# A four-layer graph stack: weights in 512-byte rows, selection constants built on chip, key spread in halves, other engine orders

**Profile.** How to read it: one execution, slowest core, us unless ns; L and a number is a source line. 1 busy time by engine, 2 the same in 40 slices (tenths; PEclk the granted TensorE clock), 3 DMA queues, 4 the chain that set the end, 5 groups by cost and what they waited for, 6 DMA issues and landing times.

```text
span 262.8 us, 5343 instructions; the slowest of 8 cores (261.3 to 262.8 us)
## 1 busy us (share of the span) xinstructions
PE 235.7 (90%) x1658; PEld 157.9 (60%) x1658; DVE 219.0 (83%) x487; ACT 204.2 (78%) x537; POOL 142.1 (54%) x155
## 2 busy tenths in 40 slices
PE   6499779798799998999999979999999899999791
PEld 2387346587576786779697556664555355545440
DVE  1118999999999999999997988886586789878975
ACT  1325999799999998999996797958787667766650
POOL 4006199989675579986567746167643532114010
PEclk9558999999999999999999999999999999999998
DMA  5995000000000000000000000000000000000022
GB/s 95 208 279 171 4 1 0 2 0 2 2 1 2 0 1 2 1 2 0 4 0 0 4 0 2 0 2 0 1 4 0 1 2 0 0 2 0 9 76 80
DMA packets 7534, 6.33 MB, mean 24 GB/s; under 512 B 337, under 2 KB 6865, under 8 KB 7506
## 3 DMA queue, kind: packets, MB, share of 16 engines
q1 hardware_dynamic: 5394, 4.94, 7.8%
q10 hardware_dynamic: 2112, 1.05, 1.3%
HBM read 4.94 MB, written 1.05 MB: 23 GB/s over the span
## 4 chain that ended last, share of the span: by engine, by line
PE 43%; POOL 17%; DVE 14%; issue 11%; ACT 9%; DMA 4%; DVEq 1%; SPq 0%; POOLq 0%; ACTq 0%
PE banks L486 9%; PE banks L488 8%; PE banks L487 8%; PE banks L626 4%; DMA fc_sb<-in_fc 4%; ACT prob L872 3%; PE banks L734 3%; PE banks L721 3%; POOL ln_rstd_t L1032 2%; DVE negmax L1263 2%; POOL prob L1077 2%; PE banks L700 2%; POOL diff_t L1104 2%; POOL l_mask_t L1060 2%; POOL diff_t L1111 2%
## 5 line engine op out<-in xcount | busy, mean ns | idle before, releaser
L872 ACT ACTIVATE prob<-prob,negmax 128x128 f32<-128x128 f32 x128 | 49.4, 394 | 0.9 <-DVE negmax L1266 0.9
L1077 POOL TENSOR_TENSOR prob<-prob,rowinv 128x512 f32<-128x512 f32 x31 | 32.8, 1079 | 8.3 <-DVE rowinv L1281 8.1
L626 PE MATMUL banks<-u_t,probT 128*128 128x128 f32 x256 | 31.3, 277 | 1.4 <-DVE probT L1287 1.4
L626 PEld LDWEIGHTS banks<-u_t,probT 128*128 128x128 f32 x256 | 29.9, 192 | 2.6 <-DVE probT L1287 1.8
L872 ACT ACTIVATION_READ_ACCUMULATOR prob<-prob,negmax 128x1 f32 x128 | 24.8, 194 | 0.0
L1124 POOL TENSOR_TENSOR hs_lo<-hs,hs_hi 128x512 f16<-128x512 f32 x8 | 10.0, 1246 | 24.8 <-ACT hs_hi L990 12.0
L488 PE MATMUL banks<-hs_hi,whh_lo 128*128 128x512 f16 x60 | 22.7, 379 | 0.0
L487 PE MATMUL banks<-hs_lo,whh_hi 128*128 128x512 f16 x60 | 22.7, 379 | 0.0
L488 PE MATMUL banks<-agg_hi_t,wih_lo 128*128 128x512 f16 x60 | 22.7, 379 | 0.0
L487 PE MATMUL banks<-agg_lo_t,wih_hi 128*128 128x512 f16 x60 | 22.7, 379 | 0.0
L486 PE MATMUL banks<-hs_hi,whh_hi 128*128 128x512 f16 x60 | 22.7, 379 | 0.0
(11 more groups left out here) (199 smaller groups left out, 676.1 us busy)
## 6 DMA issues: line engine op xcount, KB each, us to landing
xw<-in_x SPq DMA_DIRECT2D x4, 256.0 KB, 8.8
fc_sb<-in_fc SPq DMA_DIRECT2D x2, 512.0 KB, 9.6
adj_in<-in_adj SPq DMA_DIRECT2D x4, 256.0 KB, 9.7
out<-xw ACTq DMA_DIRECT2D x4, 256.0 KB, 2.4
weight_sb<-in_weight SPq DMA_DIRECT2D x1, 589.0 KB, 9.8
gru_sb<-in_gru SPq DMA_DIRECT2D x1, 512.0 KB, 9.2
k_rows<-in_q_select SPq DMA_DIRECT2D x1, 256.0 KB, 8.8
fcb_sb_kq<-in_fcb SPq DMA_DIRECT2D x1, 128.0 KB, 9.7
```

The source lines that it names most:

```text
L626: last = mm(bank_of(st)[:, 0:D], probT[:, b % RPT, cols(h)], u_t[:, b % RU, cols(h)], start=(h == 0), stop=(h == HEADS - 1))
L872: a.activation(prob[:, b % RP, cols(h)], prob[:, b % RP, cols(h)], ACT.Exp, bias=negmax[:, b % RP, h:h + 1], accum_out=rowsum[:, b % RP, h ...
L1077: p.tensor_tensor(four(prob[:, b % RP, c]), four(prob[:, b % RP, c]), rowinv[:, b % RP, 4 * half:4 * half + 4].unsqueeze(2) .broadcast_to( ...
```

**Old kernel.**

| | before |
|---|---|
| median of 3 runs | 264.17 us (263.91 to 287.14) |
| profiled execution, its own time | 264.59 us |
| span of the profiled core | 262.8 us |
| TensorE busy | 235.7 us (90%) |
| VectorE busy | 219.0 us (83%) |
| ScalarE busy | 204.2 us (78%) |
| GpSimd busy | 142.1 us (54%) |
| DMA | 6.33 MB in 7534 packets |
| fc_sb load, issue to landing | 9.6 us, 512 KB, twice |
| selection loads (q_select, k_select) and fcb | 256, 128 and 128 KB; 8.8, 10.8 and 9.7 us |

**Computes.**

```python
h = relu(layernorm(x)); x = x + L0(h)  # 8-head graph attention, leaky 0.01, sigmoid at the end
h = relu(layernorm(x)); x = x + L1(h)  # 1-head graph attention, leaky 0.2
h = relu(layernorm(x)); x = x + L2(h)  # (1+eps)h + adj h, then a two-layer MLP, hidden 256
h = relu(layernorm(x)); x = x + L3(h)  # 5 steps of a gated recurrent unit, below

# L0
feat = (h @ fc_w + fc_b) per head; q = feat @ q_w + q_b; k = feat @ k_w + k_b
attn = softmax(leaky_relu(q + k.T + (1 - adj) * -1e9))
out = sigmoid(concat(attn @ feat) @ fp_w + fp_b + h)
# L3
for l in range(5):
    agg = adj.T @ (h @ weight[l])
    gi, gh = agg @ w_ih.T + b_ih, h @ w_hh.T + b_hh
    r, z = sigmoid(i_r + h_r), sigmoid(i_z + h_z)
    n = tanh(i_n + r * h_n)
    h = (1 - z) * n + z * h
```

**Patch.** The two halves of the folded weights (fc) and the recurrent weights are stored in DRAM as one 128x128 block after the other, so each partition reads rows of 512 bytes. The three constant loads are gone: ScalarE copies the selection rows out of the first pack, and places the bias columns in a tile that GpSimd has set to zero. KB, which spreads the key over the heads, is two steps of four heads, and VectorE takes one of the eight. The first six recurrent steps use tanh. The recurrent steps have another order of groups, and all four engines have other orders and banks; the warm-up products read a tile of their own, and three more stand before the last outputs.

```diff
-GRU_GROUPS = (0, 0, 1, 0, 1, 2, 3, 0, 1, 2, 3, 0, 1, 2, 3, 1, 2, 3, 2, 3)
+GRU_GROUPS = (0, 0, 1, 0, 1, 2, 3, 0, 2, 3, 1, 2, 3, 0, 2, 3, 1, 2, 3, 1)
-SIGMOID_FROM = 0
-WARM_UP = 12
+SIGMOID_FROM = 6
+WARM_UP = (12,3)
...
     "tensor": """
-        PH@0 HT:0,0@0 PQ@1 PB@2 KQ:0@0 PG:0@1 PG:1@2 S:0@4,5 S:1@6,7 PO@3 PS@2 S:2@6,7 S:3@4,5 HT:0,1@1 U:0@0,6
...
+        PH:0@0 PQ@0 HT:0,0@1 PG:0@2 PG:1@3 PB@4 KQ:0@1 U:0@0,3 U:1@2,0 PS@1 S:0@4,5 S:1@6,7 HT:0,1@3 PO@2 PW:0@0
...
-        XT:0@7 GU:17@1 T:18@0 GH:18@6 AG:18@1 XT:1@0 T:19@3 GR:18@2 AG:19@7 GI:18@3 GU:18@2 GR:19@6 GH:19@7 GI:19@2
-        GU:19@6 XT:2@7 XT:3@6
...
+        AG:18@4 GH:18@2 GH:19@5 AG:19@3 GR:18@6 GR:19@4 GI:18@6 GI:19@7 GU:18@4 GU:19@6 XT:0@7 PH:1@5 XT:1@7 XT:2@6
+        XT:3@5
...
     "scalar": """
-        LA:0,0 HT:0,0 PQ PF PB KQ:0 PG:0 PG:1 LA:0,1 LK:0 LK:1 E:0 PS PO HT:0,1 U:0,0 E:1 LK:2 KQ:1 PW:0 PT:0,1 PW:1
...
+        PX PK:0 LA:0,0 PF HT:0,0 PK:1 PQ PG:0 PG:1 PL:0 PB PL:1 KQ:0 U:0,0 LA:0,1 U:1,0 U:1,1 PS HT:0,1 LK:0 LK:1 PO
...
     "gpsimd": """
...
+        DF:5 DF:7 HW:7 LO:7 HW:10 LO:11 ZD:13 HW:14 DF:15 DF:17 HW:17 HW:19
...
     "vector": """
...
-        XT:0 XT:1 GM:18 AG:19 GI:18 DF:18 GM:19 GI:19 HW:18 DF:19 ZD:19 HW:19 XT:2 XT:3
...
+        LO:16 GM:17 GI:17 AG:18 AG:19 GM:18 ZD:17 GM:19 GI:18 GI:19 DF:18 DF:19 ZD:18 ZD:19 XT:0 HW:18 XT:1 XT:2 XT:3
...
-                sp.dma_start(fc_sb[:, 0], fc_pack[:, 0]).then_inc(fc_loaded.sem, 16)
-                sp.dma_start(fcb_sb_kq[:, :, :], fcb_pack).then_inc(fcb_loaded.sem, 16)
+                sp.dma_start(fc_sb[:, 0], fc_pack[0].rearrange("h p d -> p h d")).then_inc(fc_loaded.sem, 16)
                 sp.dma_start(row_sb[:, :], row_pack).then_inc(row_loaded.sem, 16)
                 load_adj(0)
-                sp.dma_start(k_rows[Q_ROWS:], q_select).then_inc(const_loaded.sem, 16)
-                sp.dma_start(q_rows[0:Q_ROWS], k_select).then_inc(const_loaded.sem, 16)
-                sp.dma_start(fc_sb[:, 1], fc_pack[:, 1]).then_inc(fp_loaded.sem, 16)
+                sp.dma_start(fc_sb[:, 1], fc_pack[1].rearrange("h p d -> p h d")).then_inc(fp_loaded.sem, 16)
...
-                sp.dma_start(gru_sb[:, :], gru_pack).then_inc(gru_loaded.sem, 16)
+                sp.dma_start(gru_sb[:, :].rearrange("p (l d) -> p l d", d=D), gru_pack.rearrange("l p d -> p l d")).then_inc(gru_loaded.sem, 16)
...
-                        for _ in range(WARM_UP):
-                            last = mm(bank_of(st)[:, :], wk_hi[:, 0:128], wk_hi[:, 0:W4], start=True, stop=True)
+                        for free in bank_free(st):
+                            pe.wait_ge(*free)
+                        for _ in range(WARM_UP[st[1]]):
+                            last = mm(bank_of(st)[:, :], zeros[:, 0:128], zeros[:, :], start=True, stop=True)
...
-                        pe.wait_ge(*fcb_loaded.at(0))
+                        pe.wait_ge(*fcb_placed.at(1))
...
-                        pe.wait_ge(*k_block.at(g))
-                        pe.wait_ge(*const_loaded.at(1))
+                        pe.wait_ge(*const_set.at(g % 2))
                         for half in range(2):
+                            pe.wait_ge(*k_block.at(g, half))
...
+                    elif kind == "PX":
+                        act.wait_ge(*first_loaded.at(0))
+                        act.wait_ge(*zeroed.at(5))
+                        a.activation(fcb_k[:, 0:Q_ROWS].rearrange("p (half j h) -> p half j h", j=GB, h=HEADS),
+                                     fcb_sb.unsqueeze(1).unsqueeze(1).broadcast_to([128, 2, GB, HEADS]), ACT.Copy)\
+                            .then_inc(fcb_placed.sem, 1)
+                        a.activation(q_places(fcb_q), fcb_sb.unsqueeze(1).broadcast_to([128, 2, HEADS]), ACT.Copy)\
+                            .then_inc(fcb_placed.sem, 1)
+                    elif kind == "PK":
+
+                        act.wait_ge(*first_loaded.at(0))
+                        a.activation(k_rows[Q_ROWS:, st[1]],
+                                     row_head[Q_ROWS:].unsqueeze(2).broadcast_to([128 - Q_ROWS, HEADS, N]), ACT.Copy)
+                        a.activation(four(q_rows[0:Q_ROWS, st[1]]),
+                                     row_graph[0:Q_ROWS].unsqueeze(2).broadcast_to([Q_ROWS, GB, N]), ACT.Copy)\
+                            .then_inc(const_set.sem("scalar"), 1)
...
-                        p.tensor_tensor(k_rows[0:Q_ROWS, g % 2], k_t[:, :].unsqueeze(1).broadcast_to([Q_ROWS, HEADS, N]),
-                                        row_head[0:Q_ROWS].unsqueeze(2).broadcast_to([Q_ROWS, HEADS, N]), ALU.mult)\
-                            .then_inc(k_block.sem, 1)
+                        p.tensor_tensor(k_rows[0:Q_ROWS, g % 2, heads], k_t[:, :].unsqueeze(1).broadcast_to([Q_ROWS, 4, N]),
+                                        row_head[0:Q_ROWS, heads].unsqueeze(2).broadcast_to([Q_ROWS, 4, N]), ALU.mult)\
+                            .then_inc(k_block.sem("gpsimd"), 1)
```

More of the change, by code:

```diff
@@ L22 @@
 AT_ROW_HEAD = AT_FCB + HEADS
-FIRST_COLS = AT_ROW_HEAD + HEADS
+AT_ROW_GRAPH = AT_ROW_HEAD + HEADS
+FIRST_COLS = AT_ROW_GRAPH + GB
 AT_L1W, AT_L1WT, AT_L1A = 0, 128, 256
@@ new lines @@
+        PW:1@5 PT:2@2,3 O:1@7 S:7@4,5 U:4@2,6 O:2@3 PT:3@7,0 ADJ:1@1 ADJ:2@2 ADJ:3@6 U:5@3,0 O:3@7 U:6@3,1 S:8@4,5
+        PT:4@0,2 PW:2@6 U:7@1,2 PT:5@0,7 S:9@4,5 O:4@0 O:5@3 S:10@4,5 HT:0,3@7 U:8@6,0 PW:3@1 PW:4@2 HT:1,0@0 PT:6@6,7
+        KQ:3@4 PT:7@0,1 D1:0@7 O:6@6 PT:8@0,2 O:7@3 S:11@0,1 S:12@4,5 V1:0@7 U:9@6,3 PT:9@2,0 O:8@1 PT1:0@7 S:13@4,5
+        U:10@0,2 O:9@3 PT:10@1,7 O1:0@6 S:14@4,5 U:11@7,0 U:12@1,2 PT:11@7,0 O:10@6 U:13@7,4 U:14@6,3 O:11@0 HT:1,1@2
+        Z:0@1 U:15@0,7 S:15@4,5 D1:1@2 V1:1@1 H:0@4,2 PT:12@5,4 Y:0@2 PT1:1@4 O:12@5 O1:1@1 PT:13@6,4 HT:1,2@3
@@ new lines @@
+        PT:14@2,1 O:13@6 HT3:0@4 D1:2@3 O:14@4 PT:15@5,3 Z:1@2 O:15@5 V1:2@4 PT1:2@5 H:1@2,4 O1:2@5 AG:0@2 Y:1@4
+        HT:1,3@5 GU:0@3 GH:0@2 D1:3@5 GR:0@4 Z:2@5 GI:0@2 V1:3@4 H:2@5,2 PT1:3@3 HT3:1@6 Y:2@2 O1:3@3 T:1@4 GH:1@2
+        GH:2@5 AG:1@3 AG:2@4 GR:1@6 GR:2@4 GI:1@5 GI:2@6 Z:3@7 GU:1@4 GU:2@6 H:3@7,4 HT3:2@6 Y:3@7 T:3@6 T:4@4 GH:3@5
+        AG:3@2 GH:4@3 AG:4@4 GR:3@7 GR:4@2 GI:3@7 HT3:3@3 GI:4@6 GU:3@2 GU:4@7 AG:5@2 AG:6@3 GH:5@6 GR:5@4 GR:6@5
+        T:7@4 GI:5@7 GU:5@6 GH:6@3 GI:6@7 AG:7@2 GU:6@4 GR:7@3 GI:7@2 GU:7@4 GH:7@5 T:8@7 GH:8@4 T:9@3 T:10@6 AG:8@7
@@ new lines @@
+        GH:9@5 AG:9@3 GR:8@2 GR:9@7 AG:10@6 GI:8@2 GI:9@7 GU:8@4 GU:9@7 GH:10@5 GU:10@4 GR:10@7 GI:10@6 T:11@2 GH:11@3
+        T:12@4 T:13@5 AG:11@2 GH:12@6 AG:12@4 GR:11@7 GI:11@2 GU:11@5 AG:13@3 GR:12@4 GI:12@2 GU:12@5 GU:13@4 GI:13@5
+        T:14@3 GH:13@2 GH:14@6 AG:14@7 GR:13@3 GR:14@4 T:15@3 T:16@7 GI:14@2 GU:14@5 AG:15@6 AG:16@7 GH:15@4 GH:16@2
+        GR:15@3 GR:16@5 GI:15@3 GU:15@4 GI:16@3 T:17@5 GU:16@4 AG:17@3 GH:17@5 GR:17@2 GI:17@3 T:18@4 GU:17@7 T:19@6
+        AG:18@4 GH:18@2 GH:19@5 AG:19@3 GR:18@6 GR:19@4 GI:18@6 GI:19@7 GU:18@4 GU:19@6 XT:0@7 PH:1@5 XT:1@7 XT:2@6
@@ new lines @@
+        U:5,0 E:5 X1:0 U:6,1 LK:6 PT:4,0 PW:2 LK:7 E:6 E:7 U:7,0 HT:0,3 E:8 HT:1,0 PW:3 PW:4 LK:9 PT:6,0 KQ:3 LK:10
+        PT:7,0 E:9 E:10 X1:1 E1:0 V1:0 PT:9,1 LK:11 PT1:0 E:11 PT:10,0 U:10,0 LK:12 LK:13 U:11,0 U:11,1 E:12 LK:14
+        LA:2,0 E:13 HT:1,1 Z:0 E:14 X1:2 H:0 E1:1 PT:12,0 LK:15 PT1:1 V1:1 U:14,0 U:14,1 E:15 HT:1,2 PT:14,0 PT:14,1
+        PL:2 HT3:0 N:0 U:15,0 LA:2,1 I:0 PT:15,0 PI U:15,1 Z:1 E1:2 X1:3 V1:2 PT1:2 H:1 AG:0 HT:1,3 GU:0 LA:2,2 GH:0
+        GR:0 Z:2 E1:3 GN:0 H:2 HT3:1 V1:3 PT1:3 I:1 N:1 T:1 AG:1 AG:2 GH:1 GH:2 GR:1 LA:2,3 GR:2 GN:1 Z:3 GN:2 GU:1
@@ new lines @@
+        GU:2 H:3 HT3:2 HI:1 HI:2 T:3 T:4 AG:3 AG:4 GH:3 N:2 GR:3 GH:4 GR:4 I:2 N:3 GN:3 GU:3 HT3:3 I:3 AG:5 AG:6 HI:3
+        GN:4 GU:4 GR:5 GR:6 T:7 GN:5 GU:5 AG:7 GN:6 GU:6 HI:5 GU:7 GR:7 T:8 T:9 AG:8 GN:7 AG:9 T:10 GR:8 GR:9 HI:7
+        GN:8 GN:9 AG:10 GU:8 GU:9 HI:8 HI:9 GR:10 GU:10 T:11 T:12 AG:11 GN:10 AG:12 T:13 GR:11 GN:11 GU:11 AG:13 GR:12
+        HI:10 HI:11 GU:12 GN:12 T:14 GU:13 AG:14 GR:13 GR:14 T:15 T:16 GN:13 GN:14 AG:15 AG:16 GU:14 GR:15 GR:16 HI:14
+        GN:15 GU:15 T:17 GN:16 AG:17 GU:16 HI:15 T:18 GR:17 T:19 AG:18 AG:19 GN:17 GR:18 GU:17 GR:19 GN:18 GN:19 GU:18
@@ L117 @@
+        GU:19 XT:0 XT:1 XT:2 XT:3
     """,
     "gpsimd": """
[L119 to L122, removed]
@@ L123 @@
-        AL:3 LN:1,3 XL:2 LN:2,2 LN:3,1 LA:3,1 DF:1 J:1 LN:2,3 XL:3 LN:3,2 J:2 LN:3,3 LA:3,3 DF:3 ZD:3 LO:3 DF:4 ZD:4
-        HW:4 LO:5 ZD:6 LO:6 HW:7 ZD:8 HW:8 DF:9 DF:10 HW:10 HW:12 LO:13 HW:14 DF:16 HW:16 ZD:18
+        PC LN:0,0 AM:0 LN:0,1 PL:0 KB:0,0 LN:0,2 XB:0 LN:0,3 NM:0,0 KB:1,0 KB:1,1 NM:0,1 XB:1 NM:1,0 NM:1,1 NM:2,0
+        NM:2,1 NM:3,0 NM:3,1 AM:2 AM:3 KB:2,0 KB:2,1 NM:4,0 NM:4,1 NM:5,0 NM:5,1 LN:1,0 AL:2 LA:1,0 NM:6,0 NM:6,1
+        NM:7,0 NM:7,1 NM:8,0 PL:1 NM:8,1 KB:3,0 KB:3,1 NM:9,0 NM:9,1 XB:2 NM:10,0 NM:10,1 NM:11,0 NM:11,1 LN:1,1
@@ L139 @@
[L139 to L142 removed]
```

(79 more changed lines are left out.)

47 lines of the change are left out of this document (6 added, 41 removed).

**Predicted.** TensorE was taken to bound the middle, leaving gains only at the two ends and in ScalarE's table reloads. The sum 264.2 - 2 - 0.5 - 1.5 - 1.5 = 258.7 was rounded to 258 us, range 251.5 to 264.5.

**Effect.** Change in run time: -1.5%.

The changed kernel took 260.01 us (median of 4, 259.31 to 260.52) against 264.04 us; the ratio of the two times is 0.9853, 95% interval 0.9838 to 0.9868. It is 1.5% faster, about 4 us. The medians are of all executions, and the ratios leave out those in a slower state of the chip, as one of 287.14 us here, without which the median before is 263.91 us.

The account below looks back on a forecast made before the run.

Parts of the forecast that it names:

- start -2: At the start, 512 KB of constants fewer in flight beside the first fc_sb load, about 2 us at 263 GB/s.
- table loads -0.5: Recurrent overlap: five ScalarE table loads go, about 5 us saved; six biased evictions add 4 us; off the path, minus 0.5.
- end -1.5: Last steps: three groups in rotation, about minus 3 us; one more output block and last add on GpSimd return 1.5 us.
- interlocking -1.5: All orders of steps interlock anew, with no single place named; given minus 1.5 us.
- The class it held likeliest: Whole kernel faster by over 2%, chance 0.52, against within 2% at 0.38 and slower at 0.10.
- the 0.7 us by which the sum was rounded down: Sum of 258.7 us taken down to 258 for small waits that a reordering can also remove.
- The strongest counter-case: At the start, 512-byte rows land 4 us later; PG ahead of KQ needs them, the softmax stage shifts: 266 us.

**Why the prediction was right in direction and 2 us too low.**

The forecast was 258 us (251.5 to 264.5) with four terms: start -2, table loads -0.5, end -1.5, interlocking -1.5. The kernel took 260.01 us against 264.04, ratio 0.9853.

**The main cause.** The largest part of the gain is in the softmax stage of the first layer, from its first to its last exponential: 99.7 us before, 94.2 us after on the slowest cores, and 92.7 to 94.3 us over all eight. VectorE and ScalarE are saturated there (98.1 and 95.9 us busy of 99.7), and the change took work out of it: 7.5 us of VectorE's and 5.0 us of ScalarE's. Six of 15 value evictions on ScalarE (3.6 us) and nine of 32 normalization statistics on VectorE (1.8 us) left the stage, partly for the start, where the engines wait for the first key and query, and partly for the time behind the stage.

Two runs show that work in this stage is paid for. With the value products of the first two graphs, two bias products and the first folded recurrent weight, with their evictions, put back behind the first logits, the kernel took 264.86 us, 4.85 us more; 6 us of it appeared among the exponentials of the first four graphs (23.7 against 17.6 us), and the stage took 98.2 to 100.1 us over the cores. With nothing moved but one group's statistics from the start into the stage, the first four graphs took 19.1 to 19.2 us. That 4.85 us is as much as the whole gain doesn't make these moves the whole cause. They return only 1.5 of VectorE's 7.5 us and 2.8 of ScalarE's 5.0, and part of their price is that TensorE works them off in one block, for some us at a granted clock of 0.50 (1.2 GHz), while VectorE is idle for 6.3 us; in the kernel before the same work cost less where it stood (18.9 us for those graphs). What the rest is worth, among it the key in halves and the other orders, was not tried alone.

**The step that failed.** The prediction said that TensorE bounds the middle and that "a gain can come only from the two ends and from ScalarE's table reloads". It read the stretch from 150 to 180 us, where TensorE is busy 28.28 of 30 us, and took it for the whole middle. From 28 to 128 us VectorE was busy 98.1 and ScalarE 95.9 of 99.7 us. In such a stage a step that leaves it gives back time, and the start had room: between 10 and 20 us ScalarE had been busy 2.46 us and VectorE 1.79 us. The prediction saw the moved products as filling TensorE's gaps only, and its catch-all of -1.5 us for the orders stood where -5.5 us came.

That the sum came within 2 us is partly luck: the softmax stage gave 4 us more than the term that stood for it, and the start gave 3 us less than its own. The class it held likeliest, over 2% faster (0.52), did not come, and the 0.7 us by which the sum was rounded down stood on no row.

**The start, -2 us forecast, +1.0 us on the profiled slowest cores.** That 512 KB fewer bytes are worth about 2 us was nearly right: with three loads of together 512 KB put back at the same places, into tiles that nothing reads then, the kernel took 262.81 us, 2.8 us more. But the start took on the work above, so the first exponential starts at 26.4 to 29.2 us over the cores where it started at 26.4 to 28.0. So the removed loads seem to make room for the moved work rather than a shorter start: an estimate, since with the loads back the first exponential starts at 28.7 to 32.5 us. The order also made VectorE wait, in program order, for loads that the first key doesn't need: on the slowest core the third x load ended the start. Putting the step that needs it behind the first key and query gave nothing (260.75 us), since the first fc load and the products behind it were a path nearly as long and the step cost its time later.

**The 512-byte rows.** The strongest counter-case was that they land late and shift the softmax stage. They do neither harm nor good: with rows of 4 KB the kernel took 260.17 us. The Trainium skill, page "DMA: Bandwidth & Descriptors", section "Specifications", puts the smallest transfer for line rate at 512 bytes; the run agrees, with 0.16 us between the two lengths.

**The end, -3 + 1.5 us forecast.** The mechanism was right, and the net a little small. Three groups in turn cover the latency of a step: with the old rotation put back, the late recurrent steps, from the ninth step's product with the aggregate on, took 56.1 and 56.3 us in two variants against 51.1 us, and TensorE was idle 2.6 to 2.7 us in them against 0.2. The tail came out 2.1 us longer, 10.1 against 8.0 us: three output blocks stand behind the last update where two did, and that update is on GpSimd (1.26 us against VectorE's 0.69). The rows give net 3.1 us, of which about 0.9 us are two aggregation steps that the new order does ahead of the cut, so about 2.2 us is the estimate, and between the kernel before and the changed one the ninth step and all behind it gave 2.6 us; 1.5 us was forecast. The totals of those two runs (270.99 and 269.01 us) are not the rotation's price, because the edits lost 6 to 9 us at the joint.

**Table loads, -0.5 us forecast.** They went as forecast in number: five loads in the recurrent overlap became one, and the five added evictions on ScalarE (a sixth is on VectorE) cost a good part of what was saved. ScalarE in the changed kernel, 123 to 200 us:

```profile
L986 ACT ACTIVATE hnb_t<-banks,bhn_sb 128x512 f32<-128x512 f32 x5 | 3.3, 689 | 0.0
...
L978 ACT ACT_TABLE_LOAD x1 | 1.3, 1283 | 0.4 <-PE banks L486 0.4
```

Four loads of 1283 ns less, 5.1 us, against 3.3 us of evictions on ScalarE and one eviction on VectorE. The Trainium skill, page "ScalarE: Activation LUTs", section "What ACT_TABLE_LOAD costs", measures about 1283 ns for a load and a drain of about 1380 ns with it. The trace has the first number and not the second: in the kernel before, one load began at 164.13 us and the next ACTIVATE at 165.43 us, and it followed the ACTIVATE ahead of it by 0.01 us. What the tanh form is worth in time was not tried alone; the overlap that holds it, from the last exponential to the ninth step, grew from 65.2 to 66.7 us, with work in it that was put behind the softmax stage (VectorE 53.88 to 60.71 us).

The parts don't add up to the 4 us: on the profiled slowest cores the softmax stage gave 5.5 us and the late steps 4.7, and the start, the overlap and the tail took back 1.0, 1.5 and 2.1; and in the other executions the slowest core needed 0.4 to 1.2 us more than in the profiled one.

**What to carry to other kernels.**

Cut both traces at the same events and add up each engine's work between them: where two engines have no idle time left, moving work out of the stage can pay even if it is only moved, and steps put into it cost. Check that both cuts hold the same work, as another order of steps can carry some of it over the cut. Loads that are removed at the start may pay by making room for other work rather than by an earlier first result. With in-order engines, ask of each early step which load it waits for and what stands behind it; but removing one such wait pays only down to the next path.
